# Scan stage of a decoder block with channels on partitions, and a native W_out product

**Trace summary.** One profiled execution on the slowest core, in us unless ns is written; L12 is line 12 of the kernel. 1 busy time (PEld: TensorE's weight loads), 2 busy tenths in 40 slices (PEclk: granted clock), 3 DMA queues, 4 the chain that ended last, 5 costly groups with the idle time before them and its releaser, 6 DMA issues.

```text
span 443.9 us, 8164 instructions; the slowest of 8 cores (440.1 to 443.9 us)
## 1 busy us (share of the span) xinstructions
PE 409.4 (92%) x2880; PEld 375.7 (85%) x2880; DVE 308.1 (69%) x715; ACT 247.8 (56%) x599; POOL 145.7 (33%) x153
## 2 busy tenths in 40 slices
PE   6597999978787969999999999999999999999996
PEld 6586999957666858898999999988999999999994
DVE  2567999897887865856554645575797777876662
ACT  3437877763543435467656666755654554555440
POOL 4255500286345342446755556732000000000000
PEclk8889899995978879999999999999999999999999
DMA  7943555400622022240422224222276666556401
GB/s 185 275 135 106 179 184 175 143 3 10 204 72 71 1 72 72 72 126 19 143 72 75 72 72 144 72 72 73 72 247 201 202 205 195 190 186 212 145 1 41
DMA packets 11207, 53.21 MB, mean 120 GB/s; under 512 B 1552, under 2 KB 2112, under 8 KB 11168
## 3 DMA queue, kind: packets, MB, share of 16 engines
q1 hardware_dynamic: 10288, 51.28, 35.7%
q0 software_dynamic: 336, 0.65, 0.9%
q10 hardware_dynamic: 544, 0.77, 0.7%
HBM read 52.24 MB, written 0.46 MB: 119 GB/s over the span
## 4 chain that ended last, share of the span: by engine, by line
PE 74%; DVE 13%; ACT 4%; issue 3%; DMA 3%; POOL 1%; SPq 1%; DVEq 0%; ACTq 0%
PE bank L179 21%; PE bank L180 21%; PE bank L181 21%; DMA w_raw<-in_w_dram 3%; PE bank L664 3%; PE bank L767 2%; DVE part L1512 2%; DVE rstd L1514 2%; PE bank L656 1%; ACT square L1046 1%; DVE w_lo L1329 1%; DVE xn L1502 1%; DVE xn L1517 1%; DVE steps_lo L1458 1%; DVE conv L1420 1%
## 5 line engine op out<-in xcount | busy, mean ns | idle before, releaser
L179 PE MATMUL bank<-xt,w_hi 128*128 128x224 f32 x476 | 132.4, 278 | 4.1 <-DVE conv L1420 3.7
L180 PE MATMUL bank<-xt,w_hi 128*128 128x224 f32 x476 | 131.7, 277 | 0.0
L181 PE MATMUL bank<-xt,w_lo 128*128 128x224 f32 x476 | 131.0, 275 | 0.0
L908 ACT ACTIVATE w_hi<-w_raw 128x512 fp32r<-128x512 f32 x192 | 111.3, 625 | 9.0 <-DMA w_raw<-in_w_dram 6.6
L1193 POOL TENSOR_TENSOR w_lo<-w_raw,w_hi 128x512 fp32r<-128x512 f32 x61 | 77.9, 1296 | 101.9 <-ACT w_hi L908 101.9
L179 PEld LDWEIGHTS bank<-xt,w_hi 128*128 128x128 f32 x476 | 91.9, 193 | 8.1 <-issue 5.1
L180 PEld LDWEIGHTS bank<-xt,w_hi 128*128 128x128 f32 x476 | 92.0, 193 | 1.6
L181 PEld LDWEIGHTS bank<-xt,w_lo 128*128 128x128 f32 x476 | 92.1, 193 | 0.0
L1329 DVE TENSOR_TENSOR w_lo<-w_raw,w_hi 128x512 fp32r<-128x512 f32 x131 | 83.8, 691 | 6.7 <-ACT w_hi L908 6.6
L1162 ACT ACTIVATE silu<-bank 128x224 f32<-128x224 f32 x33 | 11.8, 357 | 53.2 <-PE bank L181 53.1
L1739 DVE TENSOR_TENSOR scaled<-silu,scale 128x224 f32<-128x224 f32 (+3 forms) x41 | 16.0, 389 | 27.8 <-ACT silu L1162 27.7
(11 more groups left out here) (209 smaller groups left out, 885.0 us busy)
## 6 DMA issues: line engine op xcount, KB each, us to landing
w_raw<-in_w_dram SPq DMA_DIRECT2D x63, 768.0 KB, 4.5
w_raw<-in_w_dram SPq DMA_DIRECT2D x3, 256.0 KB, 6.7
c_raw<-in_ctx_t_dram ACTq DMA_DIRECT2D x2, 376.0 KB, 8.1
x<-in_x_dram SPq DMA_DIRECT2D x2, 224.0 KB, 11.1
out_dram<-x SPq DMA_DIRECT2D x2, 224.0 KB, 2.5
b_out<-in_b_out_dram POOLq DMA_DIRECT2D x1, 224.0 KB, 8.8
par<-in_par_dram POOLq DMA_DIRECT2D x1, 148.0 KB, 7.8
mask_raw<-in_mask_dram POOLq DMA_DIRECT2D x1, 82.0 KB, 12.3
```

Of the source, the lines that this page charges most:

```text
L179: pe.matmul(out, w_hi, x_hi, start=start, stop=False)
L180: pe.matmul(out, w_hi, x_lo, start=False, stop=False)
L181: return pe.matmul(out, w_lo, x_hi, start=False, stop=stop)
L908: act.activation(hi(unit), raw(unit), ACT.Copy).then_inc(hi_done["act"], 1)
```

**Old kernel.**

| | before |
|---|---|
| time, median of 3 | 446.47 us |
| the profiled execution | 445.75 us |
| its span, slowest core | 443.9 us |
| PE busy | 409.4 us (92%) |
| DVE busy | 308.1 us (69%) |
| ACT busy | 247.8 us (56%) |
| POOL busy | 145.7 us (33%) |
| TensorE share of the chain that ended last | 74% |
| VectorE share of that chain | 13% |

**Computes.**

```
x, Bm, Cm = silu(conv(...));  dt = softplus(dt + dt_bias);  a = exp(dt * -exp(A_log))
states = scan of (a, dt * x * Bm) over tokens
y = einsum('blhps,blhs->blhp', states, Ch) + D_param * x
y = y.reshape(Bb, Ll, D_SSM) * silu(z)
yg = y.reshape(Bb, Ll, G, D_SSM // G)
var = mean(yg * yg, axis=-1)
y = (yg * rsqrt(var + EPS)).reshape(Bb, Ll, D_SSM) * norm_w
return y @ W_out + b_out
```

**Modification.** Scan products now have channels on partitions: x·dt is the stationary operand (64 channels), `mix` the moving one, and two heads share a bank, one in partitions 0 to 63, one in 64 to 127; the order is lower half twice, then upper half twice. z and y are not turned, D·x is added by VectorE in PSUM. W_out is multiplied as loaded, unsplit, by native fp32 products of the weighted y; a one-column product with ones gives the sum of squares per token, and VectorE adds rstd times each group's product to x. The first group's segments and turning move into the projections; the layernorm is turned between key and value products.

```diff
-    for g in range(NG + 3):
-        units = [("out", GJ * (g - 3) + j) for j in range(GJ)] if g >= 3 else []
+    for s in range(NG + 1):
+        units = [("out", GJ * (s - 1) + j) for j in range(GJ)] if s >= 1 else []
...
+            def scan_out(g):
+                pe.wait_ge(x_dt_done, g + 1)
...
+                for b in range(NB):
+                    pe.wait_ge(mix_done, NB * g + b + 1)
+                    for i in (0, 2, 1, 3):
+                        a, o = i % 2 * HP, i // 2 * TOK + b * T
+                        ins = pe.matmul(banks[Y_BANKS[g % 2]][a:a + HP, o:o + T], x_dt[:, g % 2, b, i, :], mix[:, g % 2, b, i, :],
+                                        start=True, stop=True)
+                ins.then_inc(y_done, 1)
...
+            def variance(g):
...
+                for b in range(NB):
+                    ins = pe.matmul(banks[VAR_BANK][0:T, g * NB + b:g * NB + b + 1], squares[:, tok(b)], ones[:], start=True, stop=True)
+                ins.then_inc(var_done, 1)
...
+            def mixer_out(g):
+                pe.wait_ge(weighed_done, GJ * (g + 1))
+                for b in range(NB):
+                    if g >= 1:
+                        pe.wait_ge(group_added, NB * (g - 1) + b + 1)
...
+                    for j in range(GJ):
...
+                        ins = pe.matmul(acc[b][0:T, :], weighed[:, g % 2, j, tok(b)], raw(unit), start=j == 0, stop=j == GJ - 1)
+                    ins.then_inc(r_done, 1)
...
-            for s in range(NG + 1):
-                if 0 < s < NG:
-                    segments(s)
-                if s < NG:
-                    turn_xz(s)
...
+            for s in range(NG):
+                if s + 1 < NG:
+                    segments(s + 1)
+                    turn_x(s + 1)
+                scan_out(s)
+                if s >= 1:
+                    variance(s - 1)
+                    mixer_out(s - 1)
+            variance(NG - 1)
+            mixer_out(NG - 1)
...
             def skips(g):
...
+                    dve.scalar_tensor_tensor(part_y, xs[:, GJ * g + j, :], par[:, c, EXTRA_:EXTRA_ + 1], part_y,
+                                             ALU.mult, ALU.add).then_inc(skip_done, 1)
...
+            def add_group(g):
...
+                for b in range(NB):
+                    dve.wait_ge(r_done, NB * g + b + 1)
...
+                    dve.scalar_tensor_tensor(x[:, b, :], acc[b][0:T, :], rstd[:, v, b:b + 1], x[:, b, :],
+                                             ALU.mult, ALU.add).then_inc(added if g == NG - 1 else group_added, 1)
...
+            for s in range(NG):
+                if s + 1 < NG:
+                    times_dt(s + 1)
+                if s + 2 < NG:
+                    for b in range(NB):
+                        steps(NB * (s + 2) + b)
+                skips(s)
+                gated(s)
+                split(("scan", s))
+                if s >= 1:
+                    add_group(s - 1)
```

More of the change, by code:

```diff
@@ L34 @@
 PROJ_BANKS = (4, 5, 6, 7, 0, 1)
+VAR_BANK, TURN_BANK, Y_BANKS = 4, 5, (6, 7)
 NBC = 4
@@ L84, in stream_plan @@
         slots.append((("in", g), units, units))
-    for g in range(NG + 3):
-        units = [("out", GJ * (g - 3) + j) for j in range(GJ)] if g >= 3 else []
-        pair = [("k", 1), ("v", 1)] if g == NG + 2 else []
-        slots.append((("scan", g), pair + units, units + pair))
+    for s in range(NG + 1):
+        units = [("out", GJ * (s - 1) + j) for j in range(GJ)] if s >= 1 else []
+        pair = [("k", 1), ("v", 1)] if s == NG else []
+        slots.append((("scan", s), pair + units, units + pair))
     units = [("q", h) for h in range(5)]
@@ L116 @@
 assert len(STREAM) % PIECE == 0 and sorted(STREAM) == sorted(u for _, _, used in SLOTS for u in used)
+PARTED = [u for u in STREAM if u[0] != "out"]
+PLACE = {u: i for i, u in enumerate(PARTED)}
 def split_slots():
@@ L122, in split_slots @@
     out, least = {}, 0
[L123 to L126, removed]
+    for i, u in enumerate(PARTED):
+        s = used_in[PARTED[i - NRING]] + 1 if i >= NRING else (0 if i < 7 else 1)
+        piece = INDEX[u] // PIECE - NRAW
+        if piece >= 0:
+            s = max([s] + [used_in[v] + 1 for v in STREAM[piece * PIECE:(piece + 1) * PIECE] if v[0] == "out"])
         least = max(least, s)
@@ L132 @@
 SPLIT = split_slots()
-HI_ENGINE = {u: "act" for u in STREAM}
-LO_ENGINE = {u: "pool" for u in STREAM}
-for _u in STREAM:
+HI_ENGINE = {u: "act" for u in PARTED}
+LO_ENGINE = {u: "pool" for u in PARTED}
+for _u in PARTED:
     if _u[0] in ("x", "z") and _u[1] >= GJ:
         LO_ENGINE[_u] = "dve"
-    if _u[0] == "down" or _u[0] == "out" and _u[1] >= 4 or _u in (("k", 0), ("v", 0)):
+    if _u[0] == "down" or _u in (("k", 0), ("v", 0)):
         LO_ENGINE[_u] = "dve"
@@ L157 @@
 CHUNK_NO = {u: c for c, u in enumerate(CHUNKS)}
+LAST_IN = {bank: max(c for c in range(NCH) if PROJ_BANKS[c % len(PROJ_BANKS)] == bank) for bank in PROJ_BANKS}
 CONVS = [c for c, u in enumerate(CHUNKS) if u[0] in ("bc", "x")]
@@ L258, in build @@
     x_dt = ms("x_dt", [T, 2, NB, NH, HP])
[L259 to L262, removed]
+    yz = ms("yz", [P, 2, GJ, TOK])
+    weighed = ms("weighed", [P, 2, GJ, TOK])
+    square = ms("square", [P, GJ, TOK])
+    squares = ms("squares", [P, TOK])
+    ones = ms("ones", [P, 1])
+    mean_sq = ms("mean_sq", [T, 2, NB])
     log_ms = ms("log_ms", [T, 2, NB])
     rstd0 = ms("rstd0", [T, 2, NB])
-    part = ms("part", [T, 3, NB])
+    part = ms("part", [T, 2, NB])
     rstd = ms("rstd", [T, 2, NB])
     eps = ms("eps", [T, 1])
-    yt_hi = ms("yt_hi", [P, GJ, TOK], F32R)
-    yt_lo = ms("yt_lo", [P, GJ, TOK], F32R)
     mix_ctx.close()
@@ L355, in place @@
     def place(unit):
-        return INDEX[unit] % NRING
+        return PLACE[unit] % NRING
     def raw(unit):
@@ L385, in wait_place, with wait_raw_read @@
     def wait_place(eng, unit):
-        if INDEX[unit] >= NRING:
-            eng.wait_ge(*used_up(STREAM[INDEX[unit] - NRING]))
+        if PLACE[unit] >= NRING:
+            eng.wait_ge(*used_up(PARTED[PLACE[unit] - NRING]))
     def wait_hi(eng, unit):
         eng.wait_ge(hi_done[HI_ENGINE[unit]], HI_COUNT[unit])
+    def wait_raw_read(eng, unit):
+        if unit[0] == "out":
+            eng.wait_ge(*used_up(unit))
+        else:
+            wait_split(eng, unit)
     def wait_split(eng, unit):
@@ L528, in keys @@
                 if p == 1 and s == 0:
+                    pe.wait_ge(decay_done, NB * NG)
+                elif p == 1 and s == 1:
                     pe.wait_ge(x_dt_done, NG)
-                elif p == 1 and s == 1:
-                    pe.wait_ge(decay_done, NB * NG)
                 elif p < 2 and s >= 2:
@@ L602, in _, with segments @@
                 project(c)
+            def segments(g):
+                for b in range(NB):
+                    U = NB * g + b
+                    pe.wait_ge(steps_hi_done, U + 1)
+                    pe.wait_ge(steps_lo_done, U + 1)
+                    if g >= 1:
+                        pe.wait_ge(decay_done, U - 1)
+                    bank = banks[2 + b][0:T, 0:NH * T]
+                    pe.matmul(bank, below[:], steps_hi[:, b].rearrange("s h t -> s (h t)"), start=True, stop=False)
+                    pe.matmul(bank, below[:], steps_lo[:, b].rearrange("s h t -> s (h t)"), start=False, stop=True).then_inc(seg_done, 1)
@@ new lines, in turn_x @@
+            def turn_x(g):
+                pe.wait_ge(silu_done, NBC + GJ * (g + 1))
+                if g >= 1:
+                    pe.wait_ge(x_dt_done, g)
+                else:
+                    wait_read(pe, LAST_IN[TURN_BANK])
+                for b in range(NB):
+                    for j in range(GJ):
+                        o = b * GC + j * P
+                        ins = pe.transpose(banks[TURN_BANK][0:T, o:o + P], xs[:, GJ * g + j, tok(b)], ident[:])
+                ins.then_inc(x_turned, 1)
@@ new lines, in scan_out @@
+            def scan_out(g):
+                pe.wait_ge(x_dt_done, g + 1)
+                if g >= 2:
+                    pe.wait_ge(gate_done, g - 1)
+                else:
+                    wait_read(pe, LAST_IN[Y_BANKS[g]])
+                for b in range(NB):
[5 more added lines that the diff above has]
+                ins.then_inc(y_done, 1)
@@ new lines, in variance @@
+            def variance(g):
+                pe.wait_ge(squares_done, g + 1)
+                if g >= 1:
+                    pe.wait_ge(mean_done, g)
+                else:
+                    wait_read(pe, LAST_IN[VAR_BANK])
+                for b in range(NB):
[4 more added lines that the diff above has]
+                for b in range(NB):
+                    if g >= 1:
+                        pe.wait_ge(group_added, NB * (g - 1) + b + 1)
+                    else:
+                        wait_read(pe, LAST_IN[b])
+                    for j in range(GJ):
+                        unit = ("out", GJ * g + j)
+                        if b == 0:
```

(183 more changed lines are left out.)

105 lines of the change are left out of this document (23 added, 82 removed).

**Estimate beforehand.** TensorE was taken to bound the stage, partly before through rstd waits and low clock; 3 entry + 64 groups + 8.3 products + 4 layernorm = 79.3 us instead of 102, so 446.5 - 22.7 = 424 us, range 411 to 436.

**Effect.** The kernel now needs 7.1% less time.

The kernel got faster: 415.14 us, the median of 4 runs (412.54 to 415.71), against 445.9 us for the kernel before on the same chip. The ratio is 0.9287, with a 95% interval of 0.9243 to 0.9331. That is 30.8 us, against 22.7 us forecast, and it lies inside the range of 411 to 436 us. In some executions part of the cores show a lower granted clock and take longer: ratios leave such executions out, and the one kernel whose four executions were all of that kind, with VectorE's work put back, is compared core by core.

The account below looks back on a forecast made before the run.

Parts of the forecast that it names:

- The waits and the low clock: Scan stage before: TensorE idles 11.0 us before turning y, behind the rstd chain; gaps hold its clock at 0.76 and 0.66.
- TensorE's work per group: Scan stage after: scan products, W_out products, segments, turning x and variance need TensorE some 8 us a group.
- The scan products: Each group's scan products of 112 columns on TensorE: 8 x 0.24 = 1.9 us.
- The W_out product: Four native 512-column products a group on TensorE: 0.9 to 1.1 us each, 4.0 a group, against 2.8 for twelve passes.
- The rest: Segments, turning x and the variance on TensorE in each group: estimated 2 us.
- Eight groups and the entry: Scan stage after: 3 us entry plus 8 x 8 = 64 us of groups.
- VectorE is not the bound: Scan groups after: VectorE loses splits, y scaling and diagonals, gains skips and adds; estimated 7 us a group.
- The work taken off TensorE: Scan stage: turning z and y and the diagonal products go; the diagonals are 64 instructions, 13.0 us busy.
- The tail: Behind the groups: 8.3 us of key and value products and 4 us of exposed layernorm.
- The sum: From the first turned x to the queries: 79.3 us instead of 102, so 22.7 us off the path.

**Why the prediction was right, and where it was off.**

**The cause.** TensorE works its list in order, and before the change each group's list held the turning of the scaled y, which waited for gating, squares, logarithm, exponential, four small VectorE steps and a multiply. The change moves rstd behind the W_out product, where only an addition on VectorE needs it, and at the same time takes the multiply and the splits of W_out off VectorE. The two together are the main cause of the 30.8 us: taken out of the kernel before, they give 21.4 us of them. Putting only that wait back into the kernel after, with no work changed, gave 444.25 us, 29.1 us more. Taking only the wait out of the kernel before gave 436.62 us, 9.9 us less, since VectorE's list then held TensorE up. Taking out the wait and VectorE's multiply and W_out subtractions gave 424.55 us, 21.4 us less, although TensorE still did all its old work. The wait alone thus brings nearly the whole loss back, but its removal alone does not give the gain.

**The waits and the low clock, forecast: right.** The forecast named 11.0 us of idle time before the turning of y and granted clocks of 0.76 and 0.66 as the price. Over the stage, from the first turning of x behind the last projection to the queries, the idle time fell from 16.1 to 5.8 us, and the clock rose from 0.85 to 0.94 in the groups. Half clock shows behind idle time: with the wait put back, products of W_out behind 3.5 us of idle took 5.2 to 6.7 us instead of 3.67, and one clock level is twice the other (1.2 and 2.4 GHz). The Trainium skill, "TensorE: Matmul & The Clock Gate", section "What's actually happening", says that a clock gate passes all pulses or half of them depending on how busy the array has been; these products agree. But not every gap is paid again in clock. The same W_out product of the kernel after, behind the same gap, on core 5 and on core 7:

```profile
123.09 6.61 PE L678 MATMUL bank<-w_raw,weighed 128*112 128x512 f32 x8 [1.52 <-issue]
124.03 3.66 PE L678 MATMUL bank<-w_raw,weighed 128*112 128x512 f32 x8 [1.53 <-issue]
```

Core 7 never left the full clock in its groups.

**TensorE's work per group, forecast 8 us: too high, the step that missed.** It measured 6.23 us. The scan products were forecast at 8 x 0.24 = 1.9 us and took 0.97; the price came from products whose stationary operand is 112 wide, and here it is 64 wide. The W_out product was forecast at 4.0 us and took 3.54 (two instructions of 0.44 us a product). The rest was forecast at 2 us and took 1.74. Eight groups and the entry were forecast at 67 us and took 55.1, and 54.3 on the seven other cores. That is 4 to 5 us more than 8 x 6.23 = 49.8: VectorE's list, which the forecast did not count as a bound, holds TensorE up (below). The two errors run against each other, so the total came nearer to the forecast than the price of the group alone would have brought it, and that is luck.

**"VectorE is not the bound": wrong.** The forecast gave it 7 us a group beside TensorE's 8. Both came out lower, and VectorE has no air left from 93 to 129 us. Four stretches of the kernel after in this time, on core 5:

```profile
99.00:105.00 6.00, 6.00 (x37) 3.53 (x36) 5.93 (x9) 1.55 (x5) 5.04 (x6) 1.00 0.00 1
105.00:111.00 6.00, 5.62 (x36) 3.33 (x34) 5.86 (x11) 2.74 (x8) 4.41 (x5) 1.00 0.41 131
...
117.00:123.00 6.00, 4.07 (x30) 2.41 (x29) 5.86 (x9) 3.37 (x9) 6.00 (x6) 0.93 0.00 0
123.00:129.00 6.00, 5.91 (x7) 2.31 (x8) 5.86 (x11) 0.58 (x2) 3.52 (x4) 0.50 0.00 0
```

VectorE (the third figure behind the length) is busy 5.86 us or more of every 6, TensorE loses 1.9 us from 117 to 123 us, and from 123 to 129 us it runs at the half clock. That one stumble is visible in VectorE's timeline:

```profile
119.30 1.06 DVE L1508 SCALAR_TENSOR_TENSOR part<-part,rstd 112x2 f32<-112x2 f32 x1
120.39 1.81 DVE L1510 SCALAR_TENSOR_TENSOR rstd<-part,rstd 112x2 f32<-112x2 f32 x1
122.23 1.41 DVE L1518 SCALAR_TENSOR_TENSOR x<-bank,rstd,x 112x512 f32<-112x512 f32 x2
```

Two instructions on 112x2 elements, 0.16 us each in the group before, took 2.87 us; the addition that frees the W_out banks came late, TensorE idled 1.5 us, and the next W_out product took 6.61 us instead of 3.67. The clock is not what sets the length here: on core 7, at the full clock throughout, the eight groups took 54.3 us, as on the cores whose clock fell, with VectorE busy 52.1 us of them. Adding twelve plain VectorE instructions to the kernel after, with 11.3 us of VectorE time between them, made seven of its groups 11 to 14 us longer in sum, which shows the same from the other side. Part of this bound is GpSimd: VectorE's unchanged 106 instructions of the stage held it busy 60.9 to 61.9 us over the cores of the kernel after, and 54.0 to 54.5 us with the rstd wait put back, where the same work of VectorE and GpSimd was spread over a longer stage; the last section shows instructions that are held.

**The work taken off TensorE: not separated from the rest.** By the trace it is 1.1 us a group, 9 us. The kernel before with the wait, VectorE's multiply and its W_out subtractions taken out stays 9.4 us above the kernel after (14 us by the median core, 421.4 against 407.3 us), which has room for it. Putting turnings and diagonal products back into the kernel after, 1.67 us a group (7.90 against 6.23), 13 us in all, made the eight groups 7.9 us longer (62.2 against 54.3 us on seven of eight cores) and the span of the median core 8 us, and the time 3.3 us (418.48 us), as the slowest core then hardly differed from the others. So this term is worth 3 us of the time and 8 us of the median core. How the last 9.4 us split between TensorE's work and what VectorE and the layernorm's new place give was not isolated, nor why the kernel after has a core or two that take 3 to 8 us longer than the median core.

**The tail, forecast 12.3 us: near.** The key and value products and the layernorm behind the groups were forecast at 8.3 and 4 us. They took 13.7 us on core 5 and 10.5 to 11.7 us on the others. On core 5 the layernorm's chain shows: 2.1 us of idle before its turning, and the value products behind run at half pace.

**The sum.** 79.3 us were forecast for the stage and 68.8 measured on the slowest core, so 22.7 us were forecast as gain and 30.8 came. The direction and the mechanism on TensorE's side were right, the size was off by the price of TensorE's group (8 us forecast, 6.23 measured), and the second bound was missed.

**What to carry to other kernels.**

When an engine that works in order waits in each step for a statistic, let the product run unscaled and apply the scale behind it; but before counting the wait as gain, take it out on paper and ask which engine's list ends last then. Here that was VectorE, and the wait alone was worth 10 of 31 us. Once two engines are equally full, work added to either costs less than its duration or more: here 13 us of TensorE work made the groups 7.9 us longer, and 11.3 us of VectorE work 11 to 14. An idle gap of TensorE can be paid again in clock.

**What the runs showed of the hardware.**

Here VectorE instructions that work from SBUF alone are held while GpSimd works, and those with a PSUM operand are not. The low parts of the steps, two SBUF inputs, in the kernel after (count, then minimum, median and maximum ns):

```profile
L1454 DVE TENSOR_TENSOR steps_lo<-da_lo,tri x16: 612/1318/1568, 60.9 to 125.5; 112x448 fp32r<-112x448 f32 x16
```

The timeline of the kernel before shows the same on two equal steps of the rstd chain, the first done before GpSimd began:

```profile
156.74 0.16 DVE L1512 SCALAR_TENSOR_TENSOR part<-part,rstd 112x2 f32<-112x2 f32 x1
156.82 2.26 POOL L1264 TENSOR_TENSOR mix<-mix,cb 112x448 f32<-112x448 f32 x2 [6.81 <-ACT mix L1032]
156.94 1.07 DVE L1514 SCALAR_TENSOR_TENSOR rstd<-part,rstd 112x2 f32<-112x2 f32 x1
```

Before, the low parts of the steps had a median of 618 ns; GpSimd was then busy 48.8 us of the 102.1 of the stage, and now 43.5 of the 55.1 us of the groups. The multiply by z and the addition of rstd times a group's product, which read PSUM, hardly vary:

```profile
L1500 DVE TENSOR_TENSOR yz<-bank,zs x8: 623/624/626, 92.3 to 137.8; 128x448 f32<-128x448 f32 x8
L1518 DVE SCALAR_TENSOR_TENSOR x<-bank,rstd,x x16: 740/751/752, 99.7 to 145.4; 112x512 f32<-112x512 f32 x16
```

The multiply by rstd of the kernel before, SBUF to SBUF:

```profile
L1517 DVE TENSOR_SCALAR xn<-xn,rstd x16: 340/350/3629, 111.5 to 179.7; 112x256 f32<-112x256 f32 x16
```

The Trainium skill, "GPSIMD Engine Reference", section "Key points", says that GpSimd shares its SBUF interfaces with VectorE and contends with VectorE instructions that have two SBUF inputs or run in a two-port mode; the low parts of the steps, with two SBUF inputs, agree. The multiply by rstd has one SBUF input and one scalar a partition; that it ran in a two-port mode is not shown by a row, only that it was held, for up to 3.6 us. In this change the multiply that read SBUF gives way to an addition that reads PSUM, which leaves this contention.

Eight native products with 64 stationary and 112 moving columns took 0.97 us (0.06 us an instruction), and before, with 112 stationary and 64 moving, 1.5 us (0.09). More moving columns took less time here. The Trainium skill, "TensorEngine Tiling (Array Packing)", section "When to Use Tiling", gives twice the column tiles where the stationary side has 64 columns; whether the gain here is that or the narrower weight load was not separated. The order of the two halves made no difference, 415.11 against 415.14 us.
